# A delta-rule attention and expert layer: row-wise inversion, joint router weights, and another order of the preparation and expert steps

## The diff under test

- The inversion of the levels 8 and 16 works on rows: X is copied transposed into a new tile XT, and Y is written transposed, so that both operands of a product are read along adjacent elements. All of the last level is on VectorE; GpSimd's `invert` is gone.
- Router: the high and low weights lie side by side, so one matmul of 16 columns replaces two of 8, and a reduction on VectorE adds the two parts.
- The projection tiles come in the order K, K, V, Q, Q, V (before K, V, K, V, Q, Q).
- K's normalisation and its scaling by beta go from GpSimd to VectorE in the recurrence. The preparation steps start one chunk earlier, and ScalarE squares K and Q before it takes V's silu.
- `SOLVE` goes from 18 to 16: 14 expert steps instead of 16 lie beside the inversion. The 8 expert steps of the recurrence stand at chunks 6 to 13 instead of 4 to 11. Two more follow behind the recurrence.

```diff
-        AT_STAGE = [2, 2, 3, 2, 3, 2, 2]
-        SOLVE = 18
+        AT_STAGE = [2, 2, 2, 2, 2, 1, 1, 2]
+        SOLVE = 16
         NORM = 32
         def expert_at(c, prepares):
             if prepares:
-                return SOLVE + c - 4 if 4 <= c < NC - 4 else None
+                return SOLVE + c - 6 if 6 <= c < NC - 2 else None
...
         def multiply(eng, out4, left, right):
             k4 = out4.shape
             return eng.tensor_tensor(out4, left.unsqueeze(2).broadcast_to(k4), right.rearrange("p j c -> p c j").unsqueeze(1).broadcast_to(k4), ALU.mult)
+        def multiply_rows(eng, out4, left, right):
+            k4 = out4.shape
+            return eng.tensor_tensor(out4, left.unsqueeze(2).broadcast_to(k4), right.unsqueeze(1).broadcast_to(k4), ALU.mult)
...
-        TILES = [None, (0, 0), (2, 0), (0, 1), (2, 1), (1, 0), (1, 1)]
+        TILES = [None, (0, 0), (0, 1), (2, 0), (1, 0), (1, 1), (2, 1)]
...
             def router(b):
...
-                        last = three(px[0][:, t * E:(t + 1) * E], a, c, wr_hi[:, k, :], wr_lo[:, k, :], k == 0, k == KT - 1)
+                        pe.matmul(px[0][:, 2 * t * E:2 * (t + 1) * E], a, wr_parts[:, k, :, :].rearrange("p j e -> p (j e)"), start=k == 0, stop=False)
+                        last = pe.matmul(px[0][:, 2 * t * E:(2 * t + 1) * E], c, wr_hi[:, k, :], start=False, stop=k == KT - 1)
...
             def halves_of_8(b):
+                own_i(dve.tensor_copy(XT8, first))
...
-                    own_i(multiply(dve, products[k], A3[:, mid:end, lo:mid], X3[:, lo:mid, lo:mid]))
+                    own_i(multiply_rows(dve, products[k], A3[:, mid:end, lo:mid], XT8[:, k, :, :]))
...
             def invert_large(b, step):
...
                 step()
+                own_i(dve.tensor_copy(XT16, X3[:, 0:S, 0:S].rearrange("p j c -> p c j")))
+                own_i.wait()
+                own_i(multiply_rows(dve, left, A3[:, S:C, 0:S], XT16[:, 0:Q, :]))
                 step()
+                own_i(multiply_rows(dve, right, A3[:, S:C, Q:S], XT16[:, Q:S, Q:S]))
                 step()
+                own_i.wait()
+                own_i(dve.tensor_reduce(YT[:, 0:Q, :].rearrange("p c i -> p i c"), left, AX.X, ALU.add))
                 step()
+                own_i(dve.tensor_reduce(YT[:, Q:S, :].rearrange("p c i -> p i c"), right, AX.X, ALU.add))
                 step()
                 own_i.wait()
+                own_i(multiply_rows(dve, top, X3[:, S:S + Q, S:S + Q], YT[:, :, 0:Q]))
+                own_i(multiply_rows(dve, low, X3[:, S + Q:C, S:C], YT))
...
             def prepare(b, c):        # order after the change
+                c == 1: to_tokens(b, 0)        c == 2: betas(b)
+                c == 3: to_tokens(b, 1)        c == 4: sum_squares(own, b, 0)
+                c == 5: sum_squares(own, b, 1) c == 6: to_tokens(b, 2)
+                c == 7: sum_v(own, b)          c == 8: norm_roots(own, b); scales(b)
+                c == 9: normalise_k(dve, b); scale_k(dve, b)
+                c == 10: normalise_v(b); normalise_q(b)
+                c == 11: k_to_channels(b)      c == 12, 13: to_channels(b, 0), (b, 1)
-                c == 2: to_tokens(b, 0)        c == 3: betas(b)
-                c == 4, 5: to_tokens(b, 1), (b, 2)
-                c == 6, 7: sum_squares(own, b, 0), (own, b, 1)
-                c == 8: sum_v(own, b)          c == 9: norm_roots(own, b); scales(b)
-                c == 10: normalise_v(b)        c == 11: normalise_q(b)
-                c == 12: k_to_channels(b)      c == 13: to_channels(b)   # both parts
```

More of the change, by code:

```diff
@@ L53 @@
 HELD = 8
-DVE_PREPARE, DVE_INVERT, DVE_MIX, DVE_OUT = 10, 40, 62, 16
+DVE_PREPARE, DVE_INVERT, DVE_MIX, DVE_OUT = 10, 42, 63, 16
 V_ADDS = HG * (TAPS - 1)
@@ L88, in build @@
         wo_all = sb("wo_all", [P, HG, D])
-        wr_hi, wr_lo = (sb(f"wr_{s}", [P, KT, E], F32R) for s in ("hi", "lo"))
+        wr_parts = sb("wr_parts", [P, KT, 2, E], F32R)
+        wr_hi, wr_lo = (wr_parts[:, :, j, :] for j in range(2))
+        lg2 = sb("lg2", [P, TT, E])
         gu_hi, gu_lo = (sb(f"gu_{s}", [P, KT, E, 2 * I], F32R) for s in ("hi", "lo"))
@@ L104, in build @@
         right1 = sb("right1", [P, 2 * G * C])
-        Y = sb("Y", [P, C * C // 4])
+        Y, XT = (sb(n, [P, C * C // 4]) for n in ("Y", "XT"))
         btr = sb("btr", [P, T])
@@ L217, in build @@
             gu_ready gated h_done hT_ready hT_done y1_done out_ok
-            setup roots_done quarter_done y_top_done pool_y_done pool_x_done dve_0 dve_p dve_i dve_a dve_y pool_a stats_done""".split()
+            setup roots_done dve_0 dve_p dve_i dve_a dve_y pool_a stats_done""".split()
         s = {n: sem(n) for n in names}
-        AT_STAGE = [2, 2, 3, 2, 3, 2, 2]
-        SOLVE = 18
+        AT_STAGE = [2, 2, 2, 2, 2, 1, 1, 2]
+        SOLVE = 16
         NORM = 32
@@ L236, in build @@
         A3, X3 = (m[:].rearrange("p (i j) -> p i j", j=C) for m in (A, X))
-        pool_prod = y[:, 1:3, :].rearrange("p j n -> p (j n)")
         S, Q = C // 2, C // 4
@@ L265, in v_product @@
             return v_prods[:, k * T:(k + 1) * T]
-        TILES = [None, (0, 0), (2, 0), (0, 1), (2, 1), (1, 0), (1, 1)]
-        FREED = [("proj_free", 5, 1), ("proj_free", 5, 2), ("v_products", HG, 1), ("proj_free", 5, 3), ("v_products", HG, 2)]
+        TILES = [None, (0, 0), (0, 1), (2, 0), (1, 0), (1, 1), (2, 1)]
+        FREED = [("proj_free", 5, 1), ("proj_free", 5, 2), ("proj_free", 5, 3), ("v_products", HG, 1), ("proj_free", 5, 4)]
         def proj_bank(b, n):
@@ L686, in body @@
                 if prepares:
-                    for j in range(3):
-                        silu(b + 1, j)
+                    silu(b + 1, 0)
+                    silu(b + 1, 1)
+                    square(b + 1, 0)
+                    square(b + 1, 1)
+                    silu(b + 1, 2)
+                    square(b + 1, 2)
                 for c in range(1, NC - 1):
@@ L691, in body @@
                         step(expert_at(c, prepares))
-                    if prepares and 4 <= c < 7:
-                        square(b + 1, c - 4)
                 first = after_recurrence(prepares)
@@ L727, in mask_p @@
                 pool.tensor_tensor(blocks(pt), blocks(pt), causal[:].unsqueeze(1).broadcast_to((P, G, C)), ALU.mult).then_inc(s["pm_done"], 1)
[L729 to L735, removed]
             def convolve_v(b):
@@ L779, in body @@
                     low_parts(1)
-                invert(b)
                 if first:
@@ L784, in body @@
                     convolve_v(b + 1)
-                if prepares:
-                    normalise_k(pool, b + 1)
-                    scale_k(pool, b + 1)
             convolve_v(0)
@@ L941, in k_to_channels, with to_channels @@
                 dve.transpose(knf, kn).then_inc(s["knf_done"], 1)
-            def to_channels(b):
-                dve.wait_ge(s["Rk_done"], b + 1)
-                dve.transpose(rhs1[:, :, 0:C], R[:, :, 0:C]).then_inc(s["rhs1_done"], 1)
+            def to_channels(b, part):
+                if part == 0:
+                    dve.wait_ge(s["Rk_done"], b + 1)
+                    dve.transpose(rhs1[:, :, 0:C], R[:, :, 0:C]).then_inc(s["rhs1_done"], 1)
+                    return
                 dve.wait_ge(s["qn_done"], b + 1)
@@ L1006, in halves_of_8 @@
                 products = [cube(prod, k * Q ** 3, Q, Q, Q) for k in range(2)]
+                first = X_wide.rearrange("p (k m) -> p k m", k=2)[:, :, 0:Q * C].rearrange("p k (j n) -> p k n j", n=C)[:, :, 0:Q, :]
+                XT8 = XT[:, 0:2 * Q * Q].rearrange("p (k c j) -> p k c j", k=2, j=Q)
+                own_i.wait()
+                own_i(dve.tensor_copy(XT8, first))
                 own_i.wait()
                 for k, lo, mid, end in pairs:
-                    own_i(multiply(dve, products[k], A3[:, mid:end, lo:mid], X3[:, lo:mid, lo:mid]))
+                    own_i(multiply_rows(dve, products[k], A3[:, mid:end, lo:mid], XT8[:, k, :, :]))
                 yield 0
@@ L1012, in halves_of_8 @@
                 for k, lo, mid, end in pairs:
-                    own_i(dve.tensor_reduce(Y3(k, Q), products[k], AX.X, ALU.add))
+                    own_i(dve.tensor_reduce(Y3(k, Q).rearrange("p c i -> p i c"), products[k], AX.X, ALU.add))
                 yield 1
@@ L1016, in halves_of_8 @@
                 for k, lo, mid, end in pairs:
-                    own_i(multiply(dve, products[k], X3[:, mid:end, mid:end], Y3(k, Q)))
+                    own_i(multiply_rows(dve, products[k], X3[:, mid:end, mid:end], Y3(k, Q)))
                 yield 2
@@ L1020, in halves_of_8 @@
                 for k, lo, mid, end in pairs:
[L1021 to L1025, removed]
+                    own_i(dve.tensor_reduce(X3[:, mid:end, lo:mid], products[k], AX.X, ALU.add))
                 yield 3
@@ L1029, in invert_large @@
                 own_i.begin(b, own_i.n)
[L1030 to L1035, removed]
+                YT, XT16 = Y3(0, S), XT[:].rearrange("p (c j) -> p c j", j=S)
```

(66 more changed lines are left out.)

## The program it belongs to

```python
# x: (4, 512, 256) f32; H = 8 heads of 32
q, k, v = (silu(conv4(x @ W, taps)) for W in (Wq, Wk, Wv))   # causal conv, 4 taps
q, k = l2norm(q), l2norm(k)
beta = sigmoid(x @ Wb)
def step(S, inp):                                 # scanned over 512 tokens
    u = b_[..., None] * (v_ - einsum('bhk,bhkv->bhv', k_, S))
    S = S + einsum('bhk,bhv->bhkv', k_, u)
    return S, einsum('bhk,bhkv->bhv', q_ * 32 ** -0.5, S)
o = o * rsqrt(mean(o * o) + 1e-5) * norm_w
x = layernorm(x + o @ Wo)
# experts: 8, of width 176, the best 2 weighted; all 8 are computed
probs = softmax(x @ Wr); combine = normalised top-2 of probs
y = einsum over e of combine_e * ((silu(x @ Wg[e]) * (x @ Wu[e])) @ Wd[e])
x = layernorm(x + y)
```

## The kernel as it stood

| what | before |
|---|---|
| median of 3 runs | 642.48 us (641.12 to 646.86) |
| profiled execution, its own time | 644.3 us |
| profiled execution, span | 642.5 us |
| TensorE matmul busy | 445.0 us (69%) |
| TensorE weight load busy | 390.0 us (61%) |
| VectorE busy | 420.0 us (65%) |
| ScalarE busy | 213.7 us (33%) |
| GpSimd busy | 108.7 us (17%) |
| chain that ended last | TensorE 53%, VectorE 36%, issue 5%, ScalarE 3% |

### Its profile

One profiled execution on the slowest core, in us unless ns is written; L12 is line 12 of the kernel. 1 busy time (PEld: TensorE's weight loads), 2 busy tenths in 40 slices (PEclk: granted clock), 3 DMA queues, 4 the chain that ended last, 5 costly groups with the idle time before them and its releaser, 6 DMA issues.

```text
span 642.5 us, 17267 instructions
## 1 busy us (share of the span) xinstructions
PE 445.0 (69%) x7704; PEld 390.0 (61%) x7704; DVE 420.0 (65%) x882; ACT 213.7 (33%) x486; POOL 108.7 (17%) x70
## 2 busy tenths in 40 slices
PE   3504008734648986959779895959769797789994
PEld 2403006524548875748679774858669686678993
DVE  4695993595886846686977756668979442664123
ACT  1723102530024445413234353412243331235441
POOL 2405560412120204031023021111113000000000
PEclk9957557955758998779969897969879897989998
DMA  5031300010000000110000100100000200001000
GB/s 145 0 122 50 87 0 3 3 42 29 2 1 0 1 5 3 34 35 3 2 0 1 35 5 2 35 2 2 2 1 0 69 4 2 3 1 34 1 1 33
DMA packets 14826, 12.80 MB, mean 20 GB/s; under 512 B 2080, under 2 KB 14752, under 8 KB 14752
## 3 DMA queue, kind: packets, MB, share of 16 engines
q1 hardware_dynamic: 13200, 11.67, 5.9%
q10 hardware_dynamic: 1552, 0.03, 0.1%
HBM read 9.60 MB, written 2.10 MB: 18 GB/s over the span
## 4 chain that ended last, share of the span: by engine, by line
PE 53%; DVE 36%; issue 5%; ACT 3%; DMA 1%; POOL 1%; ACTq 0%; DVEq 0%
PE pa L349 15%; PE py L504 9%; PE pg L341 8%; PE pg L342 7%; PE pg L343 7%; DVE big L249 5%; DVE y L887 3%; PE ph L494 2%; DVE h L1255 2%; PE pa L470 2%; DVE tok L928 1%; DVE flipped L1065 1%; DVE R L933 1%; DVE systems L1112 1%; DMA taps<-in_L_attn_conv_v 1%
## 5 line engine op out<-in xcount | busy, mean ns | idle before, releaser
L341 PE MATMUL pg<-gu_hi,x2T_hi 128*128 128x352 f32 x256 | 101.6, 397 | 16.5 <-ACT uc L656 10.0
L653 ACT ACTIVATE sg<-pg 128x176 f32<-128x176 f32 x128 | 40.6, 317 | 157.1 <-PE pg L343 157.1
L342 PE MATMUL pg<-gu_lo,x2T_hi 128*128 128x352 f32 x256 | 89.9, 351 | 0.0
L343 PE MATMUL pg<-gu_hi,x2T_lo 128*128 128x352 f32 x256 | 89.6, 350 | 0.0
L504 PE MATMUL py<-wd_all,hT 128*128 128x256 f32 x352 | 85.2, 385 | 0.3
L1255 DVE TENSOR_TENSOR h<-sg,uc 128x352 f32<-128x352 f32 x64 | 41.9, 656 | 63.5 <-ACT uc L656 63.3
L504 PEld LDWEIGHTS py<-wd_all,hT 128*128 128x128 f32 x352 | 65.7, 193 | 9.3 <-DVE x L1259 1.8
L341 PEld LDWEIGHTS pg<-gu_hi,x2T_hi 128*128 128x128 f32 x256 | 53.9, 211 | 20.6 <-ACT uc L656 10.9
L656 ACT ACTIVATE uc<-pg,cw 128x176 f32<-128x176 f32 x128 | 51.6, 403 | 10.8 <-DVE cw L1243 10.8
L342 PEld LDWEIGHTS pg<-gu_lo,x2T_hi 128*128 128x128 f32 x256 | 54.4, 213 | 0.6
L349 PE MATMUL pa<-R,flipped 32*32 32x64 f32 x1024 | 19.7, 241 | 50.5 <-DVE flipped L1065 50.5
(11 more groups left out here) (193 smaller groups left out, 855.4 us busy)
## 6 DMA issues: line engine op xcount, KB each, us to landing
y<-in_L_attn_hidden_states SPq DMA_DIRECT2D x8, 512.0 KB, 4.0
out_x<-x SPq DMA_DIRECT2D x4, 512.0 KB, 3.0
h<-in_L_ffn_Wg SPq DMA_DIRECT2D x8, 176.0 KB, 2.5
h<-in_L_ffn_Wu SPq DMA_DIRECT2D x8, 176.0 KB, 2.7
wd_all<-in_L_ffn_Wd SPq DMA_DIRECT2D x1, 1408.0 KB, 7.5
big<-in_L_attn_Wk SPq DMA_DIRECT2D x1, 256.0 KB, 4.7
big<-in_L_attn_Wq SPq DMA_DIRECT2D x1, 256.0 KB, 5.0
big<-in_L_attn_Wv SPq DMA_DIRECT2D x1, 256.0 KB, 5.4
```

The costliest lines, as they stand in the source:

```text
L341: pe.matmul(dst, a_hi, b_hi, start=first, stop=False)
L342: pe.matmul(dst, a_hi, b_lo, start=False, stop=False)
L343: return pe.matmul(dst, a_lo, b_hi, start=False, stop=last)
L653: act.activation(sg[:, n % HELD, :], pg[e % 2][:, 0:I], ACT.Silu)
```

## Measured

Faster: a run takes 4.3% less time than it did.

The kernel after the change takes 615.26 us (median, 614.59 to 615.49), against 642.12 us for the kernel before on the same chip. The ratio is 0.957, with a 95% interval of 0.952 to 0.961: about 27 us less.

The account below looks back on a forecast made before the run. VectorE's chain bounds the first sequence; later its late preparation leaves TensorE a hole in the recurrence. 642.5 - 12 (first sequence) - 8 (recurrence) - 4 (layer norm, routing) = 618.5, 620 us with VectorE's larger load; range 608 to 632.

Parts of the forecast that it names:

- The first inversion: First sequence's inversion: last-level products all on VectorE along rows, 5 us less; the smaller level 2 to 3 us.
- Its price for a strided product: Inversion products on VectorE: 2431 ns per 1,024 elements with a strided operand, against 1225 along rows.
- The 8-wide level: Smaller level of the first sequence's inversion: 2 to 3 us less.
- Layer norm and routing: VectorE works 24.27 of 25.70 us there; shorter products and router give about 1 us in each of four sequences: 4.
- The shorter router: Router in layer norm and routing: counted with the shorter products for about 1 us per sequence.
- The recurrence: Second and third sequences: expert steps at chunks 6 to 13 fill TensorE's hole, 4 us each, 8 in all.
- only shift work: Two expert steps moved behind the recurrence were to move work only; no gain or loss counted.
- The tile order: First sequence: V convolutions between those on VectorE, Q's last no longer behind another ahead of the recurrence: 3 us.
- K's normalisation on VectorE: First sequence: costs VectorE 2.4 us but no longer slows V's and Q's normalisations: 2 us gain.
- The other side, 650 us,: VectorE's added load holds up TensorE in inversion and solve, three sequences, some 10 us each; slower by over 1%: 0.03.

## Afterwards

### Why the prediction was right, and which of its terms were not

The prediction was 620 us with a range of 608 to 632; the measured time is 615.26 against 642.12. Direction and size were right, the size in part by luck, as "Where the sum was lucky" below tells. Below, a stretch is a part of one sequence in the traces: the solve (from the inverse to the recurrence), the recurrence, the part behind it up to the layer norm, layer norm with routing, and the inversion for the next sequence.

**The main cause.** The time fell because two independent parts both shorten stretches in which TensorE waits for VectorE. The row-wise inversion alone took the kernel to 0.978 of before (14 us), and the placement, together with tile order, router and K on VectorE but with the old inversion, to 0.985 (10 us). Together they give 0.957 (27 us). Inside the inversion the row layout carries it: with the same products on VectorE alone but read with a stride, the kernel stays at 0.980 (626.50 us). Row products split between VectorE and GpSimd were not run.

**The first inversion, predicted 5 us at the 16-wide level and 2 to 3 at the 8-wide level.** The first came out: the row products took 1.2 us per 1,024 elements, the wait for GpSimd was gone, and the stretch from the reading of A to the inverse fell from 42.69 to 37.37 us. Its price for a strided product, 2.4 us, was misread: it mixes the stride with GpSimd's work beside it. Strided products without GpSimd took 1.9 to 2.0 us. The 8-wide level gave nothing there. Its product pair along rows took 2.78 and 2.40 us, with a copy of 1.01 us in front, because GpSimd splits the expert weights at that time; before, the two pairs took 4.21 and 2.08 us. Later, with GpSimd idle, a pair along rows takes 1.3 us. The step that failed is that the row price was used where GpSimd runs beside it.

**Layer norm and routing, predicted 1 us per sequence.** This term was mis-sized: it is 3.4, 3.1 and 3.0 us in three sequences, and a loss of 0.5 in the fourth, which has no inversion to prepare. The shorter products gave the 1 us that the prediction counted (4.09 us became 2.84, copy included), but it did not see that GpSimd's share of the inversion ran beside the router. Two router instructions took 1.17 and 1.63 us there, and 0.19 and 0.42 us without GpSimd. With the inversion changed alone the stretch fell from 20.52 to 17.14 us; with the strided products but no GpSimd it was 18.66 us. The shorter router, also counted, shows hardly at all: in the second and third sequence the kernels with the joint router take 17.4 to 17.5 us for this stretch, and the one with the old router and the row-wise inversion 17.1; in the fourth, five kernels with the joint router take 15.06 us, that one 15.70, and the kernel after 16.29. The Trainium skill, "GPSIMD Engine Reference", section "Key points", says that GpSimd shares its SBUF interfaces with VectorE and contends with instructions that have two SBUF inputs. The trace agrees: in those microseconds a reduction (0.19 us) and a subtraction with one operand in PSUM (0.19 us) kept their times.

**The recurrence, predicted 4 us in each of two sequences.** Its own stretch became 3.6 and 4.5 us shorter. Of this, 2.2 and 2.3 us go when preparation, expert steps and the place of the reading of A are put back, and 1.5 and 1.7 when K's normalisation goes back to GpSimd. The mechanism was right: VectorE's costliest preparation stood behind TensorE's last expert step. In the last 5.14 us of the third sequence's recurrence TensorE worked 0.87 us before and 3.84 after. What failed is that two steps moved behind the recurrence "only shift work". With the old placement put back, the periods of the second and third sequence were 3.0 and 3.5 us longer, but the last sequence was 4.8 us shorter. The whole was slower by 4 us by the median and by 7 by the ratios, where the prediction counted 8.

**The tile order, predicted 3 us in the first sequence only.** In its own stretch it gave 3.2 us in the first and 2.8 and 2.4 us in the next two, as putting the old order back shows. Over a whole period, from solve to inversion, 2.0 us of it stay in the first sequence, nothing in the second (126.37 us with the old order, 126.76 with the new) and 0.4 in the third. So the term was about right, for the sequence that it named. In the second sequence, behind the recurrence, the same 613 matmuls took 25.40 us with the old order and 26.80 with the new, at granted clocks of 1.00 and 0.94. The whole kernel with the old order took 616.33 us, 1 us above the kernel after, but 5.5 above by its ratio to the kernel before; the intervals overlap, so the total stays open.

**K's normalisation on VectorE, predicted 2 us.** This step failed. V's normalisation did fall from 2.86 to 1.22 us, and the recurrence became 1.1 to 1.7 us shorter by it, yet the kernel with K back on GpSimd took 612.54 us, no slower than the kernel after. In the first sequence the recurrence is even 1.1 us longer than before; that is not K's doing, for with K back on GpSimd it is another 1.1 us longer.

**The other side, 650 us,** assumed that VectorE's larger load would hold up TensorE in inversion and solve by 10 us per sequence. VectorE's busy time fell by 21 us, for a row product costs 1.2 us instead of 1.9 and the work beside GpSimd's products is no longer slowed. Inversion and solve became shorter, by 2.1 to 3.3 and by 1.3 to 4.0 us in the first three sequences. What two expert steps fewer gave the inversion stretch depends on the clock. The 14 steps took 27.24 us at a granted clock of 0.88; 16 took 30.40 us at 0.89 in one kernel with the row-wise inversion, and 27.75 us at 0.98 in another.

**Where the sum was lucky.** The prediction adds up 24 us of gain and takes some back; the medians differ by 27, and the two profiled executions by 29.8. The first sequence up to the end of its recurrence was to give 12 us and gave 6.8: 4.7 in the inversion, 3.2 in the solve, and a recurrence 1.1 longer. Against that, two terms that the prediction put at nothing came in: the later inversions (7.7 us in all, with two expert steps fewer beside each) and the solve of the later sequences (4.5 us in all). Layer norm and routing gave 8.9 us instead of 4. The stretches behind the recurrence and the last sequence's recurrence, which it also put at nothing, took back 3.3 and 2.9 us. These errors nearly cancel, so the total bears out the direction and the recurrence term, and not each size.

What stays open is why the granted clock differs between these kernels in stretches with equal work. No run changed the clock by itself. The rows show only this: with K back on GpSimd, and with the old tile order, TensorE idled 1 to 2 us longer in a stretch, and then in the second sequence ran the part behind the recurrence at 2.4 GHz throughout (granted clock 1.00), where the kernel after spends some of it at 1.2 GHz (0.94). In the third sequence the kernel with K on GpSimd did so again, but the one with the old tile order, with TensorE idle 1.8 us longer in the solve, stayed at 0.94. The joint router was not run alone, nor the expert steps apart from the order of the preparation.

### What to carry to other kernels

Lay out a product so that the last axis of both operands is adjacent, even at the price of a small transposed copy (0.26 to 0.39 us here, 1.0 us while GpSimd worked beside it): a product of 1,024 elements went from 1.9 to 1.2 us, and one engine did the level faster than two that shared it. Before you give GpSimd a part of VectorE's work, look at what VectorE does beside it, also the small instructions of another stage. And judge a placement by the whole period: twice here, with the tile order and with K's normalisation, a step made its own stretch 1.1 to 3.2 us shorter in each sequence, and the kernel no faster that could be told.

### What the runs showed of the hardware

- A stride costs a factor of 1.5 to 1.7: a product of 2,048 elements took 2292 ns along rows and 3900 ns with one operand read at a stride of 128 bytes. With 1,024 elements it was 1220 ns along rows and 1.87 to 1.99 us with a stride. The 2.4 us of the kernel before also hold GpSimd's work beside it. The Trainium skill, "SBUF — State Buffer", section "Door 1: The DMA port swizzle", says that accesses within one 16-byte line run at full bandwidth and that each crossing pays a penalty; the trace agrees in the direction.
- GpSimd beside VectorE makes small instructions with two operands in SBUF several times longer: a multiply of 0.19 us took 1.17 us, and a subtraction of 0.19 us took 1.74 us when the split inversion was put back. The gating product of the experts (128x352, 64 times) took 656 ns on average before, 672 with the split inversion put back, 556 with the inversion alone changed and 553 after, so GpSimd's products cost VectorE 6.4 to 6.7 us there that no wait shows.
- With the row-wise inversion the same 145 matmuls beside it took 24.27 us at a granted clock of 0.98 in one kernel and 26.91 us at 0.89 in another, and the stretches were 27.75 and 30.40 us long.
